# The causal mask of an attention moves from TensorE into the VectorE instruction that takes each row's extreme

## The edit

The mask products leave TensorE. The mask becomes a 128x512 f32 tile with +1e30 above the diagonal of its last 128 columns; the query weights are scaled by -1/8, so that the scores come out negated. VectorE adds mask and scores, writes the sum into the probability tile in SBUF, and takes the row's minimum in the same instruction; a semaphore increment stands ahead of each. ScalarE takes the exponential in place from SBUF with scale -1. The scores of a block now wait for the extremes of the earlier units and no longer for their exponentials. The load of the bf16 identity goes. The local attentions are not touched.

```diff
-    cmask = sb("cmask", [P, P], BF16)
-    identb = sb("identb", [P, P], BF16)
+    cmask = sb("cmask", [P, S])
...
-        load(identb[:, :], io["identb"], const_ld)
...
-            nc.scalar.activation(prob[:, u % 4, 0:width(p)], score_ps(b, p, j)[:, 0:width(p)], ACT.Exp,
-                                 bias=negmax[:, u:u + 1],
+            nc.scalar.activation(prob[:, u % 4, 0:width(p)], prob[:, u % 4, 0:width(p)], ACT.Exp,
+                                 scale=-1.0, bias=negmax[:, u:u + 1],
                                  accum_out=den[:, b % 2, 2 * i + j:2 * i + j + 1]).then_inc(exp_done, 1)
...
-        nc.vector.tensor_scalar(wqk[:, 0, 0:P], wqk[:, 0, 0:P], SCALE, None, ALU.mult).then_inc(wq_scaled, 1)
+        nc.vector.tensor_scalar(wqk[:, 0, 0:P], wqk[:, 0, 0:P], -SCALE, None, ALU.mult).then_inc(wq_scaled, 1)
...
             dve.wait_ge(s_mm, NU * n + u + 1)
-            nc.vector.tensor_reduce(negmax[:, u:u + 1], score_ps(b, p, j)[:, 0:width(p)], AX.X, ALU.max,
-                                    negate=True).then_inc(max_done, 1)
+            dve.sem_inc(s_held, 1)
+            nc.vector.tensor_tensor_reduce(prob[:, u % 4, 0:width(p)], score_ps(b, p, j)[:, 0:width(p)],
+                                           cmask[:, S - width(p):S], 1.0, HUGE, ALU.add, ALU.min,
+                                           negmax[:, u:u + 1]).then_inc(max_done, 1)
...
-            wait_past(pe, exp_done, NU * n + 2 * p - (0 if b == 0 and p == 0 else 1))
+            wait_past(pe, max_done, NU * n + 2 * p - (0 if b == 0 and p == 0 else 1))
             if p == 0:
                 pe.wait_ge(qkT_ev, 2 * n + 2)
             for j in range(2):
-                nc.tensor.matmul(score_ps(b, p, j)[:, i * P:(i + 1) * P], identb[:, :], cmask[:, :],
-                                 start=True, stop=False, skip_group_check=True)
-            for j in range(2):
                 r = slice(64 * j, 64 * j + 64)
                 nc.tensor.matmul(score_ps(b, p, j)[:, 0:width(p)], qkT[r, b % 2, 0, i * P:(i + 1) * P],
-                                 qkT[r, b % 2, 1, 0:width(p)], start=False, stop=True, skip_group_check=True
+                                 qkT[r, b % 2, 1, 0:width(p)], start=True, stop=True, skip_group_check=True
                                  ).then_inc(s_mm, 1)
...
-    c["cmask"] = np.where(np.arange(P)[None, :] > np.arange(P)[:, None], -1e30, 0).astype(bf16)
+    c["cmask"] = np.where(np.arange(S)[None, :] - (S - P) > np.arange(P)[:, None], 1e30, 0).astype(f32)
```

More of the change, by code:

```diff
@@ L22 @@
 EPS = 1e-5
+HUGE = 3e38
 HD0 = 64
@@ L190, in attention0 @@
     s_mm = sem("s_mm")
+    s_held = sem("s_held")
     max_done = sem("max_done")
@@ L358, in _ @@
         dve.wait_ge(q_ld, 32)
-        nc.vector.tensor_scalar(wqk[:, 0, 0:P], wqk[:, 0, 0:P], SCALE, None, ALU.mult).then_inc(wq_scaled, 1)
-        nc.vector.tensor_scalar(wqk[:, 1:NP0, 0:P], wqk[:, 1:NP0, 0:P], SCALE, None, ALU.mult
+        nc.vector.tensor_scalar(wqk[:, 0, 0:P], wqk[:, 0, 0:P], -SCALE, None, ALU.mult).then_inc(wq_scaled, 1)
+        nc.vector.tensor_scalar(wqk[:, 1:NP0, 0:P], wqk[:, 1:NP0, 0:P], -SCALE, None, ALU.mult
                                 ).then_inc(wq_scaled, 1)
@@ L408, in _ @@
         dve.wait_ge(o_ld, 16 * NLATER)
+        dve.wait_ge(const_ld, 32)
         def step(n, b, final):
@@ L552, in _ @@
         latents(1)
-        pe.wait_ge(const_ld, 48)
+        pe.wait_ge(const_ld, 32)
         turn_qk(0, 0)
```

## What the kernel has to compute

```python
q = q * cos + _rotate_half(q) * sin
k = k * cos + _rotate_half(k) * sin
scores = jnp.einsum('bhsd,bhtd->bhst', q, k) / jnp.sqrt(jnp.float32(D))
causal = jnp.triu(jnp.full((S, S), -jnp.inf, dtype=jnp.float32), k=1)
scores = scores + causal[None, None]
probs = jax.nn.softmax(scores.astype(jnp.float32), axis=-1).astype(q.dtype)
out = jnp.einsum('bhst,bhtd->bhsd', probs, v)
```

## Where the time went without the edit

| | |
|---|---|
| time, median | 1646.86 us |
| span of the profiled execution | 1637.1 us |
| PE busy | 1516.4 us (93%) |
| DVE busy | 1141.8 us (70%) |
| ACT busy | 1081.8 us (66%) |
| POOL busy | 523.1 us (32%) |
| 200 to 300 us, in the first attention: PE, DVE, ACT busy | 97.88, 68.66, 56.73 us |

### Profiler output for the unedited kernel

How to read it: one execution, slowest core, us unless ns; L and a number is a source line. 1 busy time by engine, 2 the same in 40 slices (tenths; PEclk the granted TensorE clock), 3 DMA queues, 4 the chain that set the end, 5 groups by cost and what they waited for, 6 DMA issues and landing times. The chain is left out here.

```text
span 1637.1 us, 30450 instructions
## 1 busy us (share of the span) xinstructions
PE 1516.4 (93%) x10190; PEld 1032.6 (63%) x10190; DVE 1141.8 (70%) x2336; ACT 1081.8 (66%) x2499; POOL 523.1 (32%) x476
## 2 busy tenths in 40 slices
PE   7999999999979999999988999997899988999986
PEld 6777777777757888888864333332566655566654
DVE  2666666666657777777787888873677754777755
ACT  2555555555557888888865777764687854787851
POOL 1222222222231222211210000013777733677732
PEclk9999999999979999999997999977899999999998
DMA  7000000000002122121200000000000000000000
GB/s 239 2 2 0 0 0 0 0 0 0 2 4 97 72 77 73 56 77 66 75 1 1 1 1 1 1 1 1 1 2 1 1 1 0 1 2 1 1 1 26
DMA packets 18993, 36.35 MB, mean 22 GB/s; under 512 B 5764, under 2 KB 11008, under 8 KB 16704
## 3 DMA queue, kind: packets, MB, share of 16 engines
q1 hardware_dynamic: 18896, 35.09, 6.4%
HBM read 33.91 MB, written 1.18 MB: 21 GB/s over the span
## 5 line engine op out<-in xcount | busy, mean ns | idle before, releaser
L915 DVE TENSOR_TENSOR m_hidp<-m_hid,m_hidp 128x512 fp32r<-128x512 f32 x256 | 180.0, 730 | 77.3 <-ACT m_hidp L831 76.0
L305 ACT ACTIVATE a_prob<-ps,a_negmax 128x512 f32<-128x512 f32 (+3 forms) x256 | 134.2, 527 | 146.5 <-DVE a_negmax L381 146.5
L836 ACT ACTIVATE m_hid<-ps,pre_w 128x512 f32<-128x512 f32 x256 | 175.9, 688 | 62.8 <-PE ps L1064 62.1
L1064 PE MATMUL ps<-c_sb_st,m_w1p 128*128 128x512 f32 x768 | 191.9, 399 | 0.0
L1119 PE MATMUL ps<-m_hidp,m_w2p 128*128 128x512 f32 x768 | 190.0, 396 | 0.2 <-DVE m_hidp L915 0.2
L1441 ACT ACTIVATE c_sb_pT<-ps 128x512 f32<-128x512 f32 x256 | 137.6, 602 | 71.8 <-PE ps L1654 70.9
L265 POOL TENSOR_TENSOR a_qk_r<-a_qk_c,a_qk_s 128x512 f32<-128x512 f32 x64 | 81.3, 1271 | 324.4 <-DVE a_qk_s L372 324.4
L1511 DVE TENSOR_REDUCE c_sb_negmax<-ps 128x1 f32<-128x512 f32 x240 | 152.7, 685 | 40.6 <-PE ps L1639 40.4
L1064 PEld LDWEIGHTS ps<-c_sb_st,m_w1p 128*128 128x128 f32 x768 | 145.4, 190 | 37.8 <-issue 3.0
L1119 PEld LDWEIGHTS ps<-m_hidp,m_w2p 128*128 128x128 f32 x768 | 144.1, 188 | 35.8 <-DVE m_hidp L915 0.4
L2038 ACT ACTIVATE l_sb_prob<-ps,l_sb_negmax,l_sb_rn 128x192 f32<-128x192 f32 (+1 forms) x256 | 124.5, 500 | 46.8 <-DVE l_sb_negmax L2140 46.7
(11 more groups left out here) (247 smaller groups left out, 3232.0 us busy)
## 6 DMA issues: line engine op xcount, KB each, us to landing
m_gate_all<-m_gates_d SPq DMA_DIRECT2D x16, 1024.0 KB, 4.7
pre_w<-w1T SPq DMA_DIRECT2D x14, 258.0 KB, 2.7
pre_w<-w2T SPq DMA_DIRECT2D x14, 256.0 KB, 2.8
pre_wqkv<-wqkv SPq DMA_DIRECT2D x2, 768.0 KB
keep_x<-x SPq DMA_DIRECT2D x1, 1024.0 KB, 8.3
out<-keep_x SPq DMA_DIRECT2D x4, 256.0 KB, 2.4
keep_xT<-xT SPq DMA_DIRECT2D x1, 768.0 KB, 4.9
pre_m_w<-l_w SPq DMA_DIRECT2D x2, 341.0 KB
```

What stands on the lines that cost most here:

```text
L305: nc.scalar.activation(prob[:, u % 4, 0:width(p)], score_ps(b, p, j)[:, 0:width(p)], ACT.Exp, bias=negmax[:, u:u + 1], accum_out=den[:, b ...
L836: nc.scalar.activation(hid[:, c % 2, f, :], ps[:, f, :], ACT.Gelu, bias=w1[:, k, FF + f:FF + f + 1]).then_inc(gelu_done, 1)
L915: nc.vector.tensor_tensor(hidp[:, c % 2, 1, f, :], hid[:, c % 2, f, :], hidp[:, c % 2, 0, f, :], ALU.subtract).then_inc(low_done, 1)
L1064: ins = nc.tensor.matmul(ps[:, f, :], w1p[:, k, a, f * P:(f + 1) * P], xp[:, b, c, :], start=(i == 0), stop=(i == 2))
```

## Expected

TensorE was taken to set the pace in the first attention. Per step -0.40 + 0.20 + 0.06 + 0.05 = -0.09 us, times 32 about -3, and about 1 us for the mask load: 1647 us, range 1636 to 1665.

## On the chip

Run time went down by 0.64%.

The changed kernel took 1635.31 us (median of five runs, 1629.94 to 1638.67) against 1646.86 us: ratio 0.9936, interval 0.9908 to 0.9964. The ratio leaves out one of the five runs of the kernel before, which took 2377.59 us. The profiled execution of the changed kernel took 1635.31 us with a span of 1633.2 us. It is a little faster, by less than 2%, and lies 0.7 us under the predicted range. Both kernels wander by several us from run to run; timed again beside each other, 12 and 17 times, they gave 1637.6 and 1643.17 us, ratio 0.9967, interval 0.9946 to 0.9987. On another chip the kernel before took 1646.37 us (median of seven runs, 1640.41 to 1650.29).

A forecast was written before the change was run, and what follows sets the result against it.

The forecast's parts named there:

- Which pairs count: In each first-attention step, two of four mask pairs stand beside the VectorE and ScalarE chain and become idle; two are saved.
- What a pair is worth: On TensorE in the first attention, each mask pair delays the score products by 0.20 us; two saved give -0.40 per step.
- What VectorE adds: The new VectorE instruction costs 0.15 to 0.25 us more per unit: +0.2 in the chain, +0.05 left from before it.
- What ScalarE adds: Two exponentials in the chain that read SBUF add +0.06 us per step.
- The sum: Per first-attention step, saved pairs and added VectorE and ScalarE time give -0.09 us, about -3 us over 32 steps.
- The start: At the kernel's start, the wider mask load costs about 1 us.

## Afterwards

### Why the prediction was wrong

The prediction said 1647 us, between 1636 and 1665; the changed kernel took 1635.31. The main cause of the outcome: TensorE lost four pairs of mask products in each of 32 steps, but only the two pairs that stand outside a chain through VectorE and ScalarE shortened the step, and each by 0.11 us. The step fell from 13.34 to 13.18 us and the first attention alone from 468.22 to 462.59 us. With only those two pairs taken out and nothing else changed it took 461.29 us; with only the other two taken out, 468.90 us. The mechanism was forecast; two terms of the sum were mis-sized, and the low end of the range lay inside the spread of the kernel before itself.

- **Which pairs count: right.** The prediction said that the pairs of the 384- and 256-wide blocks would become idle time, because TensorE waits there for rotation, row extreme, exponential and copy. TensorE's wait ahead of the value products went from 0.30 to 0.52 us with these pairs gone, and the step stayed at 13.33 us.
- **What a pair is worth: wrong, too much.** The prediction took the 0.20 us from the start of a mask pair to the start of its scores. From the product in front to the scores the time fell by 0.11 us (projection to scores, 1.09 to 0.98): the other 0.09 us is a gap ahead of the scores, whose weights take 64 rows after products of 128, and it stays. Two pairs gave 0.22 us per step, not 0.40.
- **What VectorE adds: wrong, and the larger error.** The prediction estimated 0.15 to 0.25 us more per unit and put +0.25 per step into the sum, +0.20 of it in the chain. It compared one multiply, 0.69 us, with half of a line of two maxima that overlap, 1.29 / 2 = 0.65; one maximum takes 0.69 too. The new 128x512 instruction took 0.69 us, the exponential began 0.73 us after its start in both kernels, and the 0.09 us read of the extreme ran beside the next unit: nothing was added in the chain. Ahead of it, where +0.4 was forecast, the first wide unit started 0.15 us later after its scores, and VectorE's wait ahead of the rotation took that up (0.28 us left of 0.46). Whether the semaphore increment or the instruction itself brings these 0.15 us was not tested.
- **What ScalarE adds: right.** Two exponentials from SBUF were to cost +0.06 in the chain, a size for which the prediction named no row. The chain took 4.23 us after 4.17.
- **The sum.** Forecast -0.40 + 0.25 + 0.06 = -0.09 us per step; measured -0.22 + 0 + 0.06 = -0.16. The two wrong sizes nearly cancel, which is luck, and 32 steps give -5 us where -3 was forecast. The forecast was also not true to its own terms: a cost of 0.4 us fits into a wait of 0.46, so nothing was left to add as +0.05, and -3 us per kernel and +1 at the start give 1645 us from 1646.86, not 1647.
- **The start: wrong by about 1 us.** The wider mask load was to cost 1 us, a size with no row either. From TensorE's first product to the first scores it took 23.38 - 6.71 = 16.67 us before and 22.70 - 6.33 = 16.37 us after. The first product itself started at 6.33, 6.39 and 7.42 us in three traces with the wide mask and between 6.71 and 7.93 in five with the small one; no cost shows.
- **The range: its low end too high, about half of the distance.** From the forecast 1647 to the measured 1635.3 it is 12 us, and 5.6 of them are the change: in later runs beside each other the medians were 1643.17 us before (17 runs) and 1637.6 after (12), and the first attention alone gained 5.6 too. The rest is wandering from run to run, for which the prediction names no term: the kernel before ran between 1634.95 and 1650.81 us, so that even its fastest run lies under the range. The profiles of the changed kernel show 1177.1 and 1177.9 us for the unchanged stages against 1175.2 before, so no gain there is shown. The slower runs mostly had the lower granted clock (0.954 of full speed at 1645.46 us, 0.963 at 1633.31); what makes it differ from run to run was not tested.

That the scores wait for the extremes and no longer for the exponentials was not tried alone. In an ordinary step the old wait cost nothing: with it kept and all mask products out, a step took 13.11 us, and TensorE's one listed wait in it was the 0.52 us ahead of the value products. In the last step, where there is no next projection to fill the time, it did cost. Before, then after:

```profile
443.76 0.28 PE L474 MATMUL ps<-a_cmask,a_identb 128*128 128x128 bf16 x2 [0.64 <-ACT a_prob L305]
...
437.45 0.92 PE L478 MATMUL ps<-a_qkT 64*128 64x384 f32 x4
```

The 0.64 us that TensorE waited there for an exponential are 0.63 with all mask products out and gone in the changed kernel. In the first attention alone, from the first scores to the last group of products, this step took 16.52 us before, 16.20 without mask products and 15.76 in the changed kernel, so the new wait brought about 0.4 of the 5.6 us, an estimate.

### What to carry to other kernels

Ahead of taking work from a busy engine, find its idle gap and the chain that ends there: work that stands beside that chain is worth nothing, and work outside it counts in full. Price a removed product from the product in front of it to the one behind it, not from its own start to the next, since the one behind may start later than the removed one did. Do not take half of a line of two overlapping instructions for the time of one. Where a change moves less than 1% in one stage of a kernel that varies by 1%, time that stage by itself, and let the range of a forecast for the whole kernel leave room for its spread on both sides of the forecast change.

### What the runs showed of the hardware

- An add of a PSUM and an SBUF operand that writes 128x512 f32 and keeps the row minimum took 0.69 us, as long as a row maximum that reads PSUM alone and writes one column (0.69). At 384 and 256 columns it was 0.55 and 0.42, again equal. The read of the kept minimum, 0.08 to 0.09 us, started together with the next instruction at these widths; at 128 columns the next one started 0.08 us after it. Behind scores that VectorE waited for, the new instruction, with a semaphore increment ahead of it, started 0.15 us later than the maximum did (1.31 against 1.16 us after the scores' start).
- The exponential from SBUF, with a scale of -1, was slower than that from PSUM by about 0.03 us (0.72 against 0.69 at 512 columns, 0.61 against 0.58 at 384).
- The first weight load behind products of the same tile form (128*128) ran 0.11 us ahead of its own product, and that product started 0.11 us after the last one in front, where that had 128 f32 columns. Where the form changed, from 128*128 to 64*128 or from 128*64 to 128*128, the load started with its own product, 0.20 us after the start of the last one in front, so 0.09 us later.
